# Sorting edges in a graph network: seven columns of sixteen scattered by GpSimd and nine routed by TensorE, in place of six and ten

**Trace summary.** How to read it: one execution, slowest core, us unless ns; L and a number is a source line. 1 busy time by engine, 2 the same in 40 slices (tenths; PEclk the granted TensorE clock), 3 DMA queues, 4 the chain that set the end, 5 groups by cost and what they waited for, 6 DMA issues and landing times.

```text
span 7631.5 us, 105254 instructions
## 1 busy us (share of the span) xinstructions
PE 6255.2 (82%) x25864; PEld 3840.4 (50%) x25864; DVE 4824.6 (63%) x16592; ACT 2443.3 (32%) x7538; POOL 5053.7 (66%) x5303
## 2 busy tenths in 40 slices
PE   8997888879888888888887666667888887999991
PEld 4544555544455555444444444443555554777760
DVE  7996556555455554444444555554677667999988
ACT  3651111112111211011111222220222224888876
POOL 3657777730377777677776777776777775777760
PEclk9998988889899999799999888886999998999995
DMA  1004333344455555455556777775333345777772
GB/s 59 3 14 131 105 105 105 105 83 149 142 155 157 157 158 152 121 156 158 157 159 152 245 241 242 242 241 146 110 111 111 112 107 163 237 236 234 237 216 70
DMA packets 559179, 1141.73 MB, mean 150 GB/s; under 512 B 111895, under 2 KB 304380, under 8 KB 558462
## 3 DMA queue, kind: packets, MB, share of 16 engines
q0 software_dynamic: 249024, 659.51, 32.4%
q1 hardware_dynamic: 195886, 366.27, 13.5%
q10 hardware_dynamic: 113680, 109.21, 4.2%
HBM read 822.31 MB, written 312.26 MB: 149 GB/s over the span
## 4 chain that ended last, share of the span: by engine, by line
PE 38%; POOL 19%; DVE 14%; issue 13%; DMA 12%; ACT 1%; DVEq 1%; ACTq 0%; SPq 0%; POOLq 0%
POOL g L728 19%; PE ps L1118 14%; DMA g<-rel_d,edges 10%; PE ps L1310 4%; PE ps L1531 3%; PE ps L1340 2%; PE ps L1517 2%; DMA g<-rows_d,edges 2%; DVE AY L1795 2%; DVE edges L1662 1%; DVE AY L2075 1%; PE ps L1506 1%; PE ps L1501 1%; DVE edges L1661 1%; PE ps L1164 1%
## 5 line engine op out<-in xcount | busy, mean ns | idle before, releaser
L728 POOL DMA_INDIRECT g<-rel_d,edges x2496 | 2372.6, 951 | 1228.3 <-issue 649.9
L1795 DVE TENSOR_TENSOR AY<-AY,ps 128x256 f32 (+1 forms) x4160 | 1740.6, 418 | 2275.7 <-PE ps L1118 2256.1
L1118 PE MATMUL ps<-g,rows 128*128 128x256 f32 (+1 forms) x4160 | 1403.0, 437 | 700.4 <-DMA g<-rel_d,edges 239.3
L1118 PE MATMUL ps<-g,oh 128*128 128x256 f32 (+1 forms) x4160 | 1452.2, 455 | 288.9 <-DVE rows L1778 111.9
L1118 PEld LDWEIGHTS ps<-g,rows 128*128 128x128 f32 x4160 | 726.9, 205 | 1304.7 <-issue 577.1
L1118 PEld LDWEIGHTS ps<-g,oh 128*128 128x128 f32 x4160 | 799.4, 219 | 748.1 <-issue 365.0
L728 POOL DMA_INDIRECT g<-rows_d,edges x832 | 797.4, 958 | 280.9 <-issue 220.7
L728 POOL DMA_INDIRECT g<-in_x,edges x832 | 796.8, 958 | 276.0 <-issue 192.3
L1340 PE MATMUL ps<-AY,turned 128*128 128x512 f32 x1568 | 751.6, 603 | 0.9 <-ACT turned L755 0.9
L755 ACT ACTIVATE wt<-ps 128x512 f32<-128x512 f32 (+1 forms) x448 | 250.1, 559 | 1461.0 <-PE ps L1340 1426.5
L1778 DVE TENSOR_SCALAR rows<-col,edges 128x128 f32<-128x128 f32 x2080 | 619.6, 298 | 45.0 <-issue 24.3
(11 more groups left out here) (383 smaller groups left out, 9597.7 us busy)
## 6 DMA issues: line engine op xcount, KB each, us to landing
rel_d<-wt ACTq DMA_DIRECT2D x392, 256.0 KB, 2.4
turned_d<-AY SPq DMA_DIRECT2D x104, 512.0 KB, 4.1
wt<-turned_d SPq DMA_DIRECT2D x104, 512.0 KB
AY<-marks_d SPq DMA_DIRECT2D x104, 512.0 KB
rel_d<-g SPq DMA_DIRECT2D x49, 1024.0 KB, 4.4
g<-rel_d,edges POOLq DMA_INDIRECT x2496, 2.9
marks_d<-oh SPq DMA_DIRECT2D x104, 256.0 KB
marks_d<-rows SPq DMA_DIRECT2D x104, 256.0 KB
```

The source lines that it names most:

```text
L728: pool.indirect_dma_start(out=g[:, j, 0:width], out_offset=None, in_=table, in_offset=bass.IndirectOffsetOnAxis(ap=edges[:, word, c:c + 1] ...
L1118: ins = pe.matmul(sum_slot(order, j), one_hot_at(j % OHS), g[:, j, 0:width], start=True, stop=True)
L1795: dve.tensor_tensor(tile_at(A, t, width), tile_at(A, t, width), sum_slot(order, j), ALU.add)\
```

**Timings so far.**

| what | value |
|---|---|
| median of 3 runs | 7629.23 us |
| profiled execution, own time | 7633.53 us |
| span of its trace | 7631.5 us |
| busy, whole span: PE, DVE, ACT, POOL | 82%, 63%, 32%, 66% |
| in 200 to 300 us: PE, DVE, ACT, POOL busy of 100 us | 100.00, 97.85, 66.61, 63.87 |
| starts of consecutive passes of 832 columns on TensorE (line 1164), at 183.15 and 183.50 us | 0.35 us apart |
| last slots published (DVE line 1652) | 528.60 us |
| last scatter on POOL | 535.50 us, 0.96 long |
| POOL's memset of the accumulator (line 720) | 537.25 us, 5.55 long |
| last step's closing products on TensorE (line 1172) | 551.51 us |
| first gather on POOL (line 728) | 565.55 us |

**Task.**

```python
def _L0_gnn_ref(x, edge_index, w1, b1, g1, beta1, wr, br, wroot, w2, b2, g2, beta2):
    h = _bn(x @ w1.T + b1, g1, beta1)
    agg = jax.ops.segment_sum(h[src], dst, num_segments=n)
    h = jax.nn.gelu(agg @ wr.T + br + h @ wroot.T, approximate=False)
    return _bn(h @ w2.T + b2, g2, beta2) + x

def _L1_gnn_ref(x, edge_index, edge_type, W_rel, W_root, bias):     # 3 layers of this
    xr = jnp.einsum('nd,rde->rne', x, W_rel[l])
    agg = jax.ops.segment_sum(xr[edge_type, src], dst, num_segments=x.shape[0])
    x = jax.nn.relu(agg + x @ W_root[l] + bias[l])

def _L2_gnn_ref(h, relvectors, w_ih, w_hh, b_ih, b_hh, edge_src, edge_dst, edge_rel):
    red = jax.ops.segment_sum(h[edge_src] + relvectors[edge_rel], edge_dst, num_segments=h.shape[0])
    return _gru_cell(red, h, w_ih, w_hh, b_ih, b_hh)

def _L3_gnn_ref(x, edge_index, W, att_src, att_dst, bias, ln_gamma, ln_beta):
    h = gat_layer(x, src, dst, W, att_src, att_dst, bias)   # softmax over a node's edges
    return relu(layernorm(h + x) * ln_gamma + ln_beta)

edge_index = jnp.stack([src, dst])
x = _layernorm(x + _L0_gnn_ref(x, edge_index, ...))
x = _layernorm(x + _L1_gnn_ref(x, edge_index, edge_type_8, ...))
x = _layernorm(x + _L2_gnn_ref(x, ..., src, dst, edge_type_16))
x = _layernorm(x + _L3_gnn_ref(x, edge_index, ...))
```

**Patch.** One constant says how many columns of each half step GpSimd scatters. It was three in both halves; now it is four in the first and three in the second. TensorE, ScalarE and VectorE route the other nine. A fourth semaphore comes with it, since each of the scatters of a half has one; the rings keep their size.

```diff
-POOL_G = (3,3)
+POOL_G = (4, 3)
 ROUTES = 6
```

**Forecast.** VectorE was taken to bound the sort, its step falling to 8.9 to 9.0 us; about 20 us from the steps and 1 to 4 us at the sort's end gave about 22 us, so 7607 us, between 7597 and 7617 us.

**Outcome.** The edit hardly moved the run time (-0.16%).

| | before | after |
|---|---|---|
| median of 39 runs each, same chip | 7626.69 us (7620.81 to 7633.62) | 7614.43 us (7607.43 to 7621.37) |
| span of the profiled execution | 7631.5 us | 7614.3 us |
| last slots published | 528.60 us | 515.94 us |
| first gather | 565.55 us | 548.42 us |

The ratio of the times is 0.9984, with a 95% interval from 0.9979 to 0.9989: 12.3 us faster, 0.16%. From the first gather to the end the two traces take 7065.95 and 7065.88 us, so all of their difference lies before the first gather, where the sort is. The profiled execution of before took 7633.53 us, nearly as long as the slowest of the 39 (7633.62 us), so the spans are further apart (17.2 us) than the medians.

The account below looks back on a forecast made before the run.

Parts of the forecast that it names:

- The bound: In the sort, VectorE is the slowest of three engines at 9.36 us a step; TensorE sets 9.22 us where it paces itself.
- TensorE's step with nine columns: In the sort, TensorE loses two passes of 0.35 us, goes to 8.5 us and is no longer a bound.
- GpSimd has room: In each sort step GpSimd has some 1.7 us spare; one more scatter costs 1.26 us, seven need 8.84 or 8.97 us.
- The term that was mis-sized: VectorE's sort step: a pair of marks saves 0.51 us, a seventh scatter gives back perhaps 0.1 us, leaving about 8.95 us.
- the step part of the gain: In the sort, 46 intervals between steps that make slots, at 0.43 us each, give about 20 us.
- The end of the sort: GpSimd's 5.55 us memset holds VectorE's mark for 7.03 us; fewer marks behind the hold are worth 1 to 4 us.
- The likeliest case: Whole kernel: faster by over 0.2%, chance 0.77.
- the case that had been given a chance of 0.2: Whole kernel: time within 0.2% of the kernel before, chance 0.2.
- The feared case: In the sort, the seventh scatter disturbs VectorE's marks by 0.7 us a step: step 9.5 us, about 7637 us; slower, chance 0.03.

**Why the prediction was right about the side and the range, and too high about the gain.**

**The main cause of the measured 12.3 us.** VectorE sets the pace of the sort. With one routed column less it saves 0.54 us of marks (the one-hot matrices of a column) in each step, and the seventh scatter on GpSimd costs it 0.31 us of that again, since it stalls the linked conversions that make the slots. The step went from 9.39 to 9.14 us in the mean, and the 46 intervals together are 11.3 us shorter. With the seventh scatter left out and nothing else changed, so that one column in sixteen is missing from the sorted edges, the conversions fell from 1.12 to 0.82 us, the step to 8.84 us, and on another chip the kernel was 23.6 us faster than the one before, instead of 12.3 us. With ten columns routed as before and a seventh scatter added, most steps grew from 9.38 to 9.64 us.

**The bound.** The prediction held that VectorE, at about 9.4 us a step, and not TensorE, at 9.22 us, bounds the sort. This was right. TensorE's step with nine columns was forecast at 8.5 us; with no scatter at all it set a pace of 8.52 us.

**GpSimd has room.** Seven scatters were forecast to fit, with the two engines nearly level. They fit: the gap before a step's first scatter fell from 1.96 to 0.46 us, and 0.30 us is the plain gap. So GpSimd itself needs 9.14 - 0.16 = 8.98 us, as forecast (8.97 us). By this estimate only 0.16 us of the 0.31 us could be had back with seven scatters; the 8.84 us were reached with six.

**The term that was mis-sized.** The prediction let the seventh scatter give back "perhaps 0.1 us". It gave back 0.31 us, so the step came to 9.14 us and not to 8.95 us, and the step part of the gain to 11 us and not 20 us. The 0.1 us is about what a scatter costs on the average over the marks: before, six of them made ten pairs of marks take 5.67 us instead of 5.10 us. But the scatters start at nearly a fixed time after the slots, and so each meets the same instruction in almost every step. Six of them end before the conversions; the seventh starts 0.04 us after the first conversion and holds two of them. They are a serial passage on the engine that sets the pace. The rest of the term was right: without the seventh scatter the forecast gives 8.85 us, and 8.84 us was measured. With ten columns routed and seven scattered, the added scatter lengthened 33 of 46 steps to 9.64 us.

Two small slips in the sum changed nothing: 9.36 - 8.95 us is 0.41 us a step, where 0.43 was multiplied (19 us instead of 20), and seven times 1.26 us are 8.82 us and not 8.84. One term was left out: in the first step with marks, TensorE's 0.70 us a column set the pace, and the column less saved another 0.7 us (from the second to the third set of slots 26.55 us before, 25.85 us after).

The Trainium skill, page "SBUF — State Buffer", section "Who interferes with whom", says that VectorE and GpSimd share a pair of SBUF ports, that a copy, a cast or a tensor_scalar of VectorE can need it in its two-port modes, and that whoever issues first keeps the pair for its whole instruction. The trace agrees in which instructions suffer: marks and conversions are lengthened, the rank product (0.80 to 0.83 us) and the reduction (0.56 us) are not. It doesn't agree in how long: a scatter of 0.96 us costs a mark or a conversion only about 0.2 us, less than its whole length, and here the measurement decides. The runs show that the scatter is the cause of the stall; that a port is the way is not shown by them.

**The end of the sort.** After its last scatter GpSimd runs an iota (0.84 us) and the memset of the accumulator (5.55 us), and one of VectorE's last marks is held for 7.03 us. The prediction put this down to the memset alone. But the mark begins 1.42 us before the memset and ends 0.06 us after it, and with nine columns routed and none scattered a mark begun 0.21 us after the iota's start, 0.76 us before the memset's, was held for 6.34 us, where a mark alone takes 0.25 us. So the iota has a part in the hold. The forecast was 1 to 4 us from fewer marks behind this hold. In the traces the stretch from the last slots to the first gather is 4.5 us shorter. About 3.3 us come between the hold's end and TensorE's last step, 1.3 us go to the hold, which now ends later after the slots by one scatter, and 2.5 us come behind it, where four small products took 1.01 to 1.02, 0.70 and 1.01 us after and 1.86, 1.91, 1.27 and 1.27 us before. The stretch of these products, before and after (PE, PEld, DVE, ACT and POOL busy, then granted clock, DMA share and GB/s):

```profile
555.00:561.40 6.40, 5.70 (x8) 0.82 (x8) 0.61 (x2) 4.99 (x1) 0.00 (x0) 0.50 0.00 0
```

```profile
540.90:544.20 3.30, 3.26 (x8) 0.56 (x8) 0.00 (x0) 3.30 (x1) 0.00 (x0) 0.89 0.00 0
```

The granted clock was 0.50 before, the 1.2 GHz level, and 0.89 after, mostly at the 2.4 GHz level. This is not a steady merit of nine columns: with nine routed and six scattered, the same products again took 1.74, 1.91, 1.27 and 1.27 us. The whole stretch took 36.95 us before and 32.48 us after, 33.76 us with the fourth scatter in the second half, 34.83 us with nine routed and six scattered, and 34.80 us with ten routed and seven scattered, in one profile each. The medians are 12.3 us apart (8 to 16 us by the interval of their ratio), and the steps' 11.3 us and the 0.7 us of the first step are 12.0 us of that. How much of the 4.5 us is typical stays open.

**The number and the chances.** 7607 us was forecast with a range of 7597 to 7617 us; 7614.43 us lies in it. The gain was 12.3 us where about 22 us was forecast. The likeliest case, faster by over 0.2%, did not come: the gain of 0.16% falls into the case that had been given a chance of 0.2. That follows from the same mis-sized term. The feared case, a seventh scatter that costs VectorE 0.7 us a step, did not come either; it costs 0.3 us.

**What to carry to other kernels.**

When work is moved from a busy engine to one with spare time, ask what the helper's instruction does to the busy engine, and not only whether it fits. Where the two run in lock step, such a disturbance has a nearly fixed place: find the instruction that it will meet. A hit on a short serial passage of the engine that sets the pace costs its full length in every step in which it lands, and here the average over the loop was too low by a factor of three (0.1 against 0.31 us).

**What the runs showed of the hardware that was not expected.**

- An indirect scatter on GpSimd (0.96 us) lengthens a conversion of 16 columns on VectorE from 0.17 to 0.40 or 0.42 us, while the scatter's own 0.96 us do not change.
- The stall is a matter of hundredths. With ten columns routed and seven scattered, the five conversions begun 0.50 us after the scatter's start took 0.17 us and the 19 begun at 0.52 or 0.53 us took 0.41 or 0.42 us; of the 20 begun at 0.51 us, six took 0.17 or 0.18 us and fourteen 0.42 or 0.43 us. So a loop changed between steps of 9.43 and 9.64 us with no change in the program.
- A mark of VectorE was held for 7.03 us from 1.42 us before a 5.55 us memset on GpSimd to 0.06 us after its end, with the end of a scatter and an iota of 0.84 us in between.
